# Gates of a gated delta rule block: softplus and beta on ScalarE, GpSimd work in finer pieces, new orders on every engine

## The chip, the cores and the metric

The kernel runs on all 8 cores of one Trainium2 chip. Each core computes 128 of the 1,024 rows of the output. The metric is the device time in microseconds (us) of the slowest core. The engines are named as the profile names them: PE is TensorE (matrix products), PEld its weight load, DVE is VectorE, ACT is ScalarE, POOL is GpSimd, and SP is SyncE, which here only issues DMAs.

## The reference, cut to what matters

One block: a layer norm with modulation, a gated delta rule attention, a residual, then a second layer norm and a mixture of 16 experts (top 4) with a shared expert. What this case touches is the attention part:

```python
mod = silu(c) @ wmod                         # six rows: sa, ca, ga, sb, cb, gb
ga, gb = sign(g) * max(abs(g), 0.25)         # the residual gates
h = layernorm(x) * (1 + ca) + sa
q, k, v, z = split(h @ W_qkvz); b, a = split(h @ W_ba)
q, k, v = silu(conv4(q, k, v))               # 16 key heads, 32 value heads, 128 wide
beta = sigmoid(b)
g = -exp(A_log) * softplus(a + dt_bias); alpha = exp(g)
for t in tokens:                             # per value head, S is 128 x 128
    S = S * alpha[t]; v_new = (v[t] - S.T @ k[t]) * beta[t]
    S = S + outer(k[t], v_new); o[t] = S.T @ q[t]
og = rms(o * silu(z)) * norm_w
x = x + ga * (og @ W_out); x = x + gb * ffn(layernorm(x) * (1 + cb) + sb)
```

## The kernel before

**Tiling.** A core holds 1,024 tokens: its own 128 and the 896 ahead of them, in 8 chunks of 128. The heads go in 16 pairs; pair n is one key head with its two value heads. So a pair has 16 units (2 heads by 8 chunks), each with a 128 x 128 lower triangular matrix that has to be inverted.

**The head of the program.** Rows are normed (DVE), turned (PE) and modulated to `hT`; `L595` projects `b` and `a`. The gates come next: DVE adds the bias and forms minus the absolute value (`gates`, L1189 to L1194), ACT takes three exponentials (`exps`, L913 to L917), DVE computes beta as a reciprocal (`beta`, L1227 to L1230) and log(1+e^y) by a series of 17 instructions (`softplus`, L1209 to L1222), ACT the exponential `decay` (L920), PE turns it (`decays_turned`, L649), DVE multiplies it up along the tokens (`products`, L1235 to L1243), and SP sends it to DRAM. `residual_gates` (L1199 to L1203) is the clamp of `ga` and `gb` on DVE. `tables` (L1248, L1250) writes per-chunk factors.

**One pair.** SP loads its weights (`wq`); ACT rounds them (`round`, L927), POOL subtracts to get the low part (`split`, L1479), PE projects keys and values in six matmuls per half (`k`, `v0`, `v1`, L610), ACT copies them out (L939, L940), DVE does the convolutions (L1260, L1298), ACT the silu and the squares, PE the norms (`nk`, L672) and key products (`kk`, L680), ACT scales them (L960). DVE scans the decays (`decays`, L1173, four pieces), POOL multiplies them into the products (`triangle`, L1487, two pieces). SP writes the 16 x 16 diagonal blocks out and loads them laid out anew (`gather`, `blocks_in`), DVE inverts them (`substitute`, L1325 to L1335), SP places them back (`blocks_out`, `scatter`), and levels of small products on PE with copies on ACT build the whole inverse (`turn`, `y0`, `u0`, `y1`, `u1`, `z0`, `zt`, `t1`). `g`, then the recurrence over the chunks: `gr` (PE, L798), `st` (DVE, L1377), `ks` (PE, L805), `r` (DVE, L1363), seven times. `qs`, `pu`, `o1`, `o2`, `squares`, `scale`, `ot`, `wo` and `acc` form the output.

**What sets the order.** Every engine runs a fixed list. `order()` sorts the steps by 100 n plus a number from a table of its engine (`PE_SLOTS`, `ACT_SLOTS`, `DVE_SLOTS`, `POOL_SLOTS`, `SP_SLOTS`), with own numbers for pairs 0, 1, 14 and 15. So three pairs are in work at a time: while pair n - 2 runs its recurrence, pair n - 1 is inverted and pair n is projected. An engine never passes over a step that waits. Semaphores tie the lists together; PSUM banks go round in two rings (banks 0 and 1, banks 2 to 4), so a fill waits until the bank's last content was copied out.

After pair 15 come the second norm and the experts.

## Time and profile before

| | |
|---|---|
| Time, median of 3 runs | 791.72 us (791.27 to 795.84) |
| The profiled execution's own time | 792.96 us |
| Its span, slowest core (core 5) | 791.2 us |
| Spans of the 8 cores | 775.2, 781.2, 783.1, 784.3, 781.6, 791.2, 787.8, 779.1 us |
| PE, DVE, ACT, POOL busy on core 5 | 716.5, 636.1, 615.1, 197.3 us |
| The steady part, about 127 to 625 us | PE is busy 38.44 of each 40 us |

A row of the order of time gives the start from the span's beginning, the busy time, the engine, the line and the operation; what stands in brackets is the time that the engine sat idle before it and who ended that. PE is at work nearly all the time in the steady part, and has its long waits in the first 130 us and the last 150 us.

### The profile page before, as it was taken

The page shows a single profiled execution, that of the slowest core. Times are in us where ns is not written, and L with a number is a line of the kernel's source. Part 1 is how long each engine was busy: PE and PEld are TensorE (multiplying, and loading weights), DVE is VectorE, ACT ScalarE, POOL GpSimd, SP SyncE. Part 2 cuts the span into 40 slices and gives each one's busy share as a digit, 9 for nine tenths or more (in the row PEclk, how much of TensorE's full clock was granted, in tenths as well). Part 3 has the DMA queues.
Part 4 walks back from the last instruction along what each step waited for, and adds up shares of the span by engine and source line. Part 5 has one row for each costly group of instructions (what it writes and reads, how often), then busy time and mean ns, then how long its engine had stood idle before and what let it go on. Part 6 is the DMA issues. An engine that isn't in the chain of part 4 may idle for free.

```text
span 791.2 us, 28940 instructions; the slowest of 8 cores (775.2 to 791.2 us)
## 1 busy us (share of the span) xinstructions
PE 716.5 (91%) x12092; PEld 620.9 (78%) x12092; DVE 636.1 (80%) x1669; ACT 615.1 (78%) x1563; POOL 197.3 (25%) x136
## 2 busy tenths in 40 slices
PE   8655899999999999999999999999999998899797
PEld 7644668887888788888888878888888888788587
DVE  4888777988898988898989888888888877753545
ACT  0453888998999899999999979898989888574131
POOL 1004222232332233232323232424141413010100
PEclk9785789999999999999999999999999989886989
DMA  6121322232313040404040403132313120101920
GB/s 183 50 68 20 116 68 57 54 84 52 100 29 110 16 122 17 122 16 122 17 122 17 121 17 101 38 97 47 100 33 106 24 74 9 47 7 44 271 93 7
DMA packets 112082, 55.34 MB, mean 70 GB/s; under 512 B 81712, under 2 KB 105648, under 8 KB 109904
## 3 DMA queue, kind: packets, MB, share of 16 engines
q1 hardware_dynamic: 111952, 53.50, 25.3%
q8 instruction: 95, 1.56, 0.8%
q14 instruction: 35, 0.29, 0.1%
HBM read 49.01 MB, written 4.46 MB: 68 GB/s over the span
## 4 chain that ended last, share of the span: by engine, by line
PE 51%; ACT 20%; DVE 18%; issue 8%; DMA 1%; SPq 1%; POOL 0%; DVEq 0%; ACTq 0%
PE bank L610 11%; PE bank L805 6%; PE bank L620 6%; PE bank L798 6%; DVE cacc L1260 5%; DVE lt L1173 4%; PE bank L774 3%; PE bank L763 3%; ACT xf L1033 2%; ACT xf L1013 2%; PE bank L865 2%; PE bank L690 2%; PE bank L835 2%; ACT xpad L939 2%; ACT km L1005 2%
## 5 line engine op out<-in xcount | busy, mean ns | idle before, releaser
L1298 DVE SCALAR_TENSOR_TENSOR cacc<-xpad,cw,cacc 128x1024 f32<-128x1024 f32 x96 | 127.3, 1326 | 0.2
L1487 POOL TENSOR_TENSOR am<-am,lt 128x1024 f32<-128x1024 f32 x32 | 82.2, 2573 | 120.9 <-DVE lt L1173 87.2
L1363 DVE SCALAR_TENSOR_TENSOR rr<-bank,tab,vp 128x128 f32<-128x128 f32 x224 | 68.4, 344 | 33.4 <-PE bank L805 31.9
L610 PE MATMUL bank<-h_hi,w_hi 128*128 128x512 f32 x192 | 73.7, 468 | 14.6 <-POOL w_lo L1479 10.3
L939 ACT ACTIVATE xpad<-bank 128x512 f32<-128x512 f32 x96 | 58.9, 613 | 29.8 <-PE bank L610 29.1
L960 ACT ACTIVATE am<-bank,sj 128x128 f32<-128x128 f32 x256 | 71.4, 420 | 13.5 <-DVE sj L1280 9.7
L805 PE MATMUL bank<-st,kT 128*128 128x128 f32 x448 | 79.7, 301 | 2.1 <-DVE st L1377 1.9
L798 PE MATMUL bank<-rr,gk 128*128 128x128 f32 x384 | 70.3, 308 | 9.6 <-DVE rr L1363 9.5
L1173 DVE TENSOR_TENSOR_SCAN lt<-lt,cst 128x512 f32<-128x512 f32 x64 | 74.7, 1206 | 0.2 <-DMA lt<-decays 0.2
L798 PEld LDWEIGHTS bank<-rr,gk 128*128 128x128 f32 x384 | 57.0, 201 | 21.0 <-DVE rr L1363 14.9
L1377 DVE SCALAR_TENSOR_TENSOR st<-st,tab,bank 128x128 f32<-128x128 f32 x192 | 58.7, 343 | 17.9 <-PE bank L798 16.5
L1491 POOL TENSOR_TENSOR nk<-nk,half 128x8 f32<-128x8 f32 x16 | 26.3, 1646 | 186.2 <-DVE nk L1313 186.2
L1005 ACT ACTIVATE km<-bank,wl 128x128 f32<-128x128 f32 x224 | 67.7, 432 | 5.4 <-PE bank L722 5.1
L805 PEld LDWEIGHTS bank<-st,kT 128*128 128x128 f32 x448 | 64.1, 199 | 8.8 <-DVE st L1377 2.9
L940 ACT ACTIVATE cacc<-bank,cw 128x512 f32<-128x512 f32 x96 | 67.7, 705 | 0.1
L774 PE MATMUL bank<-km,xf 128*128 128x128 f32 x448 | 62.6, 287 | 3.4 <-ACT xf L1044 3.4
L610 PE MATMUL bank<-h_lo,w_hi 128*128 128x512 f32 x192 | 64.8, 421 | 0.0
L610 PE MATMUL bank<-h_hi,w_lo 128*128 128x512 f32 x192 | 64.0, 416 | 0.0
L774 PEld LDWEIGHTS bank<-km,xf 128*128 128x128 f32 x448 | 55.1, 195 | 10.3 <-issue 5.2
L1260 DVE SCALAR_TENSOR_TENSOR cacc<-xpad,cw,cacc 128x1024 f32<-128x1024 f32 x48 | 61.5, 1282 | 1.6 <-ACT cacc L940 0.5
L1499 POOL TENSOR_SCALAR ss<-ss 128x2 f32<-128x2 f32 x16 | 15.5, 966 | 176.3 <-ACT uu L1067 176.3
L1013 ACT ACTIVATE xf<-xc 32x256 f32<-32x256 f32 x128 | 52.7, 412 | 5.3 <-DVE xc L1346 4.0
(223 smaller groups left out, 1711.9 us busy)
## 6 DMA issues: line engine op xcount, KB each, us to landing
lt<-decays SPq DMA_DIRECT2D x16, 1024.0 KB, 5.1
wq<-in_L_attn_W_qkvz SPq DMA_DIRECT2D x16, 768.0 KB, 5.0
wo<-in_L_attn_W_out SPq DMA_DIRECT2D x16, 256.0 KB, 2.9
diagonal_blocks<-am SPq DMA_DIRECT2D x128, 16.0 KB, 1.7
nt<-diagonal_blocks SPq DMA_DIRECT2D x16, 128.0 KB, 2.0
block_inverses<-xg SPq DMA_DIRECT2D x16, 128.0 KB, 1.7
xd<-block_inverses SPq DMA_DIRECT2D x128, 16.0 KB, 2.1
am<-in_L_ffn_we SPq DMA_DIRECT2D x2, 1024.0 KB, 9.4
```

Source lines behind the costliest of these rows:

```text
L610: last = PE.matmul(b[:, :], w[:, k, col - KCOL:col - KCOL + 128], h[:, k, 512 * q:512 * (q + 1)], start=(i == 0), stop=(i == len(parts) - 1))
L774: last = PE.matmul(b[:, C * (u % 4):C * (u % 4 + 1)], xf[:, u, :], km[:, u, :], start=True, stop=True)
L798: PE.matmul(STEP[h][:, C:2 * C], gk[n % 2][:, NC * h + c, :], rr[:, h, :] if c else vp[n % 2][:, c, h, :], start=True, stop=True).then_inc ...
L805: PE.matmul(STEP[h][:, 0:C], keys[:, c, :], st[:, h, :], start=True, stop=True).then_inc(ks_full.sem, 1)
L939: A(xpad[t][:, 3 + 512 * j:3 + 512 * (j + 1)], b, ACT.Copy)
L960: last = A(am[n % 2][:, NC * h + c, :], b[:, C * i:C * (i + 1)], ACT.Copy, scale=sj[:, h, c:c + 1])
L1005: last = A(km[:, NC * h + c, :], b[:, C * (c % 4):C * (c % 4 + 1)], ACT.Copy, scale=wl[n % 2][:, h, c:c + 1])
L1013: last = A(xf[p:p + QB, group(j), p:p + QB], xc[p:p + QB, group(j), :], ACT.Copy)
L1173: V.tensor_tensor_scan(d, d, cst[:, C_ID:C_ID + 512], 0.0, ALU.mult, ALU.add).then_inc(lt_ready.sem, 1)
L1260: V.scalar_tensor_tensor(out=cacc[0][:, :], in0=xpad[0][:, j:j + T], scalar=taps[:, 0, j:j + 1], in1=cacc[0][:, :], op0=ALU.mult, op1=ALU. ...
L1298: V.scalar_tensor_tensor(out=cacc[1 + h][:, :], in0=xpad[1 + h][:, j:j + T], scalar=taps[:, 2 + h, j:j + 1], in1=cacc[1 + h][:, :], op0=AL ...
L1487: P.tensor_tensor(own, own, decay, ALU.mult).then_inc(am_ready.sem, 1)
```

## The change

- Beta and softplus leave DVE. ACT takes the exponentials as before (that of `b` now straight from PSUM), then `logs`: ln(1 + x) of two of them, then `beta` as exp(-ln(1 + e^-b)), written to its table. DVE keeps one maximum, one addition and one product.
- `round` of pair 0 stands ahead of the exponentials on ACT.
- The residual gates: ACT copies their rows out of PSUM (`gate_copy`); DVE clamps them during the recurrence of pair 0, in two tiles of their own.
- `tables` is written by ACT in place of DVE.
- POOL: `split` in two pieces (keys, then values), `triangle` in four, and `wl` moves from DVE to POOL.
- All five tables of numbers are new.

```diff
-    "gate_rows": (-379.5,), "decays_turned": (-319,), "products_turned": (3,), "k": (47.5, 61), "v0": (69, 70.5),
+    "gate_rows": (-830.5,), "decays_turned": (-293,), "products_turned": (-65,), "k": (45, 58), "v0": (69.5, 72),
...
-    "gates": (-682,), "residual_gates": (-184.5,), "softplus": (-292, -243, -195), "beta": (-592.5,),
+    "gates": (-489,), "residual_gates": (310,), "softplus": (-378,), "products": (-373,),
...
-    "split": (198,), "triangle": (273.5, 281.5), "roots": (309,), "scale": (519.5,), "split@0": (-114,),
+    "split": (210.5, 220.5), "triangle": (265, 266.5, 267.5, 276.5), "roots": (345.5,), "scale": (561,),
...
-        split = counted("weights_split", 1)
+        split = counted("weights_split", 2)
...
-        am_ready = counted("triangles_ready", 2)
+        am_ready = counted("triangles_ready", 4)
...
-        sign = yc[:, 0:8, :].rearrange("p a b -> p (a b)")
-        mag = yc[:, 8:16, :].rearrange("p a b -> p (a b)")
+        sign, mag = sb("sign", [128, 2 * D]), sb("mag", [128, 2 * D])
...
                 elif name == "decays_turned":
                     pe.wait_ge(flag("alpha_ready"), 1)
-                    pe.wait_ge(flag("b_copied"), 1)
+                    pe.wait_ge(flag("exp_ready"), 3)
                     pe.wait_ge(flag("mods_stored"), 1)
...
                 elif name == "products_turned":
                     pe.wait_ge(flag("products_ready"), 1)
-                    pe.wait_ge(flag("gates_stored"), 1)
+                    pe.wait_ge(flag("gates_copied"), 1)
...
                 elif name in ("k", "v0", "v1"):
                     b = fill(n, name, j)
-                    split.need(pe, n, 1)
+                    split.need(pe, n, 1 if name == "k" else 2)
...
@@ -913,8 +925,32 @@
                     A(tmp[2], tmp[1], ACT.Exp).then_inc(flag("exp_ready"), 1)
                     act.wait_ge(flag("gates_loaded"), 32)
                     A(tmp[6][:, 0:NH], alg, ACT.Exp).then_inc(flag("exp_ready"), 1)
-                    act.wait_ge(flag("b_copied"), 1)
-                    A(tmp[7], tmp[5], ACT.Exp, scale=-1.0).then_inc(flag("exp_ready"), 1)
+                    A(by_head(tmp[7]), ba[:, :, :, 0, :], ACT.Exp, scale=-1.0).then_inc(flag("exp_ready"), 1)
+                elif name == "logs":
+                    act.wait_ge(flag("consts_loaded"), 16)
+                    act.wait_ge(flag("exp_ready"), 3)
+                    A(tmp[2], tmp[2], ACT.Ln, bias=ones).then_inc(flag("logs_ready"), 1)
+                    A(tmp[7], tmp[7], ACT.Ln, bias=ones).then_inc(flag("logs_ready"), 1)
+                elif name == "beta":
+                    act.wait_ge(flag("logs_ready"), 2)
+                    for r in range(2):
+                        last = A(table(2)[:, :, r, :], heads_first(tmp[7])[:, :, r, :], ACT.Exp, scale=-1.0)
+                    last.then_inc(flag("beta_stored"), 1)
+                elif name == "gate_copy":
+                    act.wait_ge(flag("gate_rows"), 1)
+                    A(gate[:, :, :].rearrange("p a b -> p (a b)"), GATEB[:, :], ACT.Copy).then_inc(flag("gates_copied"), 1)
+                elif name == "tables":
+                    act.wait_ge(flag("products_turned"), 1)
+                    eb = heads_first(bank[6][:, 0:NC * NH])
+                    for r in range(2):
+                        A(table(0)[:, :, r, :], eb[:, :, r, :], ACT.Copy, scale=-1.0)
+                    act.wait_ge(flag("last_spread"), 16)
+                    A(table(1), lastb.rearrange("p (g r c) -> p g r c", g=NP, r=2), ACT.Copy).then_inc(
+                        flag("tables_ready"), 1)
                 elif name == "decay":
                     act.wait_ge(flag("g_ready"), 1)
                     A(tmp[3], tmp[4], ACT.Exp, scale=-1.0).then_inc(flag("alpha_ready"), 1)
...
-                    split.need(act, n - 1, 1)
+                    split.need(act, n - 1, 2)
...
-            aa, neg, y, gg, bb = tmp[0], tmp[1], tmp[2], tmp[4], tmp[5]
...
+            aa, neg, logs, gg = tmp[0], tmp[1], tmp[2], tmp[4]
...
@@ -1191,44 +1215,25 @@
                                          bc(dtb.unsqueeze(1), [128, NC, NH]), ALU.add))
                     then(V.tensor_scalar(neg, aa, -1.0, None, ALU.mult))
                     V.tensor_tensor(neg, aa, neg, ALU.min).then_inc(flag("neg_abs_ready"), 1)
-                    V.tensor_copy(by_head(bb), ba[:, :, :, 0, :]).then_inc(flag("b_copied"), 1)
+                    dve.wait_ge(flag("neg_abs_ready"), 1)
+                    then(V.tensor_scalar(aa, aa, 0.0, None, ALU.max))
                 elif name == "residual_gates":
-                    dve.wait_ge(flag("gate_rows"), 1)
+                    dve.wait_ge(flag("gates_copied"), 1)
...
                 elif name == "softplus":
-                    if j == 0:
-                        dve.wait_ge(flag("exp_ready"), 3)
-                        then(V.tensor_scalar(den, y, 2.0, None, ALU.add))
-                        then(V.reciprocal(den, den))
-                        then(V.tensor_tensor(y, y, den, ALU.mult))
-                        then(V.tensor_tensor(s2, y, y, ALU.mult))
-                    elif j == 1:
-                        then(V.tensor_scalar(den, s2, 1.0 / 19, None, ALU.mult))
-                        for k in range(8, 0, -1):
-                            then(V.scalar_tensor_tensor(out=den, in0=den, scalar=1.0 / (2 * k + 1), in1=s2, op0=ALU.add,
-                                                        op1=ALU.mult))
-                    else:
-                        then(V.scalar_tensor_tensor(out=den, in0=den, scalar=1.0, in1=y, op0=ALU.add, op1=ALU.mult))
-                        then(V.tensor_scalar(aa, aa, 0.0, None, ALU.max))
-                        then(V.scalar_tensor_tensor(out=aa, in0=den, scalar=2.0, in1=aa, op0=ALU.mult, op1=ALU.add))
-                        V.tensor_tensor(gg.rearrange("p (c h) -> p c h", c=NC), aa.rearrange("p (c h) -> p c h", c=NC),
-                                        bc(tmp[6][:, 0:NH].unsqueeze(1), [128, NC, NH]), ALU.mult).then_inc(flag("g_ready"), 1)
-                elif name == "beta":
-                    dve.wait_ge(flag("exp_ready"), 3)
-                    then(V.tensor_scalar(bb, tmp[7], 1.0, None, ALU.add))
-                    then(V.reciprocal(bb, bb))
-                    for r in range(2):
-                        last = V.tensor_copy(table(2)[:, :, r, :], heads_first(bb)[:, :, r, :])
-                    last.then_inc(flag("beta_stored"), 1)
+                    dve.wait_ge(flag("logs_ready"), 1)
+                    dve.wait_ge(flag("exp_ready"), 2)
+                    then(V.tensor_tensor(aa, aa, logs, ALU.add))
+                    V.tensor_tensor(gg.rearrange("p (c h) -> p c h", c=NC), aa.rearrange("p (c h) -> p c h", c=NC),
+                                    bc(tmp[6][:, 0:NH].unsqueeze(1), [128, NC, NH]), ALU.mult).then_inc(flag("g_ready"), 1)
...
-                elif name == "tables":
-                    dve.wait_ge(flag("products_turned"), 1)
-                    eb = heads_first(bank[6][:, 0:NC * NH])
-                    for r in range(2):
-                        V.tensor_scalar(table(0)[:, :, r, :], eb[:, :, r, :], -1.0, None, ALU.mult)
-                    dve.wait_ge(flag("last_spread"), 16)
-                    V.tensor_copy(table(1), lastb.rearrange("p (g r c) -> p g r c", g=NP, r=2)).then_inc(
-                        flag("tables_ready"), 1)
-                    dve.wait_ge(flag("tables_ready"), 1)
-                    dve.wait_ge(flag("consts_loaded"), 16)
...
-                elif name == "wl":
-                    sj_ready.need(dve, n, 1)
-                    lt_ready.need(dve, n, 4)
-                    km_done.need(dve, n - 2, 4)
-                    V.tensor_tensor(wl[n % 2][:, :, :], sj[:, :, :], lt[:, :, C - 1].rearrange("p (h c) -> p h c", h=2),
-                                    ALU.mult).then_inc(wl_ready.sem, 1)
...
@@ -1356,6 +1344,8 @@
                     c = j + 1
                     if c == 1:
+                        if n == 0:
+                            dve.wait_ge(flag("tables_ready"), 1)
                         vp_done.need(dve, n, 4)
                         pu_full.need(dve, n - 1, 1)
                     for h in range(2):
...
+            dve.wait_ge(flag("gates_stored"), 1)
...
@@ -1476,15 +1467,24 @@
                 if name == "split":
                     hi_ready.need(pool, n, 1)
-                    P.tensor_tensor(w_lo[:, :, :], wq[n % 2][:, :, KCOL:ZCOL], w_hi[:, :, :], ALU.subtract).then_inc(
-                        split.sem, 1)
+                    lo, hi = ((0, 128), (128, 384))[j]
+                    P.tensor_tensor(w_lo[:, :, lo:hi], wq[n % 2][:, :, KCOL + lo:KCOL + hi], w_hi[:, :, lo:hi],
+                                    ALU.subtract).then_inc(split.sem, 1)
                 elif name == "triangle":
+                    q, h = j // 2, j % 2
+                    lt_ready.need(pool, n, 2 * h + q + 1)
+                    kk_copied.need(pool, n, j + 1)
+                    units = slice(NC * h + 4 * q, NC * h + 4 * q + 4)
+                    P.tensor_tensor(am[n % 2][:, units, :], am[n % 2][:, units, :], lt[:, units, :],
+                                    ALU.mult).then_inc(am_ready.sem, 1)
+                elif name == "wl":
+                    sj_ready.need(pool, n, 1)
                     lt_ready.need(pool, n, 4)
-                    kk_copied.need(pool, n, 2 * j + 2)
-                    own = am[n % 2][:, :, :].rearrange("p (h c) i -> p h c i", h=2)[:, :, 4 * j:4 * j + 4, :]
-                    decay = lt[:, :, :].rearrange("p (h c) i -> p h c i", h=2)[:, :, 4 * j:4 * j + 4, :]
-                    P.tensor_tensor(own, own, decay, ALU.mult).then_inc(am_ready.sem, 1)
+                    km_done.need(pool, n - 2, 4)
+                    P.tensor_tensor(wl[n % 2][:, :, :], sj[:, :, :], lt[:, :, C - 1].rearrange("p (h c) -> p h c", h=2),
+                                    ALU.mult).then_inc(wl_ready.sem, 1)
```

The order as built. ScalarE at the head of the program; before, from the copy of the own rows to the copies of the first projections:

```order
L896 ACTIVATE h_own<-vp1 128x262
L913 ACT_TABLE_LOAD
L913 ACTIVATE gk0<-gk0 128x256
L915 ACTIVATE gk0<-xt 128x32
L917 ACTIVATE gk0<-gk0 128x256
L927 ACTIVATE w_hi<-wq0 128x768
```

Now:

```order
L908 ACTIVATE h_own<-vp1 128x262
L963 ACTIVATE w_hi<-wq0 128x768
L925 ACT_TABLE_LOAD
L925 ACTIVATE gk0<-gk0 128x256
L927 ACTIVATE gk0<-xt 128x32
L928 ACTIVATE gk0<-bank4 128x256
L933 ACT_TABLE_LOAD
L933 ACTIVATE gk0<-gk0,cst 128x256
L934 ACTIVATE gk0<-gk0,cst 128x256
L939 ACT_TABLE_LOAD
L939 ACTIVATE tab<-gk0 128x16x8 x2
L956 ACTIVATE gk0<-gk0 128x256
```

The rounding (`w_hi`) is first. Two table loads and five activations stand between the exponentials and the copies of the first projections.

GpSimd, pairs 0 and 1, before:

```order
L1479 TENSOR_TENSOR w_lo<-wq,w_hi 128x768
L1487 TENSOR_TENSOR am<-am,lt 128x2x512 x2
L1479 TENSOR_TENSOR w_lo<-wq,w_hi 128x768
L1491 TENSOR_TENSOR nk<-nk,half 128x8
L1492 TENSOR_TENSOR nk<-nk,half 128x1
```

Now:

```order
L1471 TENSOR_TENSOR w_lo<-wq,w_hi 128x2x128
L1471 TENSOR_TENSOR w_lo<-wq,w_hi 128x2x256
L1479 TENSOR_TENSOR am<-am,lt 128x512 x4
L1486 TENSOR_TENSOR wl<-sj,lt 128x16
L1471 TENSOR_TENSOR w_lo<-wq,w_hi 128x2x128
L1471 TENSOR_TENSOR w_lo<-wq,w_hi 128x2x256
L1491 TENSOR_TENSOR nk<-nk,half 128x8
L1492 TENSOR_TENSOR nk<-nk,half 128x1
L1479 TENSOR_TENSOR am<-am,lt 128x512 x4
```

Each large instruction is in two pieces, and a small one (`wl`) follows the triangles, ahead of the next pair's split.

VectorE in the steady part, from the scans of pair 9's decays (the recurrence is that of pair 7, the transposes pair 8's), before:

```order
L1173 SCALAR_TENSOR_TENSOR lt<-lt,cst 128x512 x3
L1269 TENSOR_SCALAR nk1<-bank0 128x8
L1375 COPY st<-bank5 128x128
L1375 COPY st<-bank6 128x128
L1272 RECIPROCAL nk1<-nk1 128x8
L1342 STREAM_TRANSPOSE xc<-xd 128x256
L1280 TENSOR_TENSOR sj<-tab,nk1 128x16
L1298 SCALAR_TENSOR_TENSOR cacc1<-xpad1,cw0,cacc1 128x1024
L1173 SCALAR_TENSOR_TENSOR lt<-lt,cst 128x512
L1363 SCALAR_TENSOR_TENSOR rr<-bank5,tab,vp0 128x128
L1363 SCALAR_TENSOR_TENSOR rr<-bank6,tab,vp0 128x128
```

Now:

```order
L1197 SCALAR_TENSOR_TENSOR lt<-lt,cst 128x512 x3
L1264 TENSOR_SCALAR nk1<-bank0 128x8
L1267 RECIPROCAL nk1<-nk1 128x8
L1275 TENSOR_TENSOR sj<-tab,nk1 128x16
L1365 COPY st<-bank5 128x128
L1365 COPY st<-bank6 128x128
L1330 STREAM_TRANSPOSE xc<-xd 128x256
L1286 SCALAR_TENSOR_TENSOR cacc1<-xpad1,cw0,cacc1 128x1024
L1353 SCALAR_TENSOR_TENSOR rr<-bank5,tab,vp0 128x128
L1353 SCALAR_TENSOR_TENSOR rr<-bank6,tab,vp0 128x128
L1367 SCALAR_TENSOR_TENSOR st<-st,tab,bank5 128x128
L1367 SCALAR_TENSOR_TENSOR st<-st,tab,bank6 128x128
```

The three small instructions of the key norms now stand together ahead of `st`, and the fourth scan comes after the first `rr` and the second `st`.

## Rows read from the trace of the kernel before

**Rows 1.** The page, part 1: busy time and share of the span by engine.

```profile
PE 716.5 (91%) x12092; PEld 620.9 (78%) x12092; DVE 636.1 (80%) x1669; ACT 615.1 (78%) x1563; POOL 197.3 (25%) x136
```

**Rows 2.** Busy time by stretch: window, PE, PEld, DVE, ACT, POOL, clock, DMA share, GB/s.

```profile
60.00:80.00 20.00, 11.96 (x36) 9.05 (x37) 16.44 (x39) 7.67 (x20) 8.60 (x5) 0.59 0.15 38
300.00:340.00 40.00, 38.44 (x735) 33.45 (x733) 35.56 (x94) 36.91 (x98) 12.91 (x9) 1.00 0.26 68
```

**Rows 3.** DMA queue of SyncE in order of time: start, duration, line, transfer.

```profile
317.28 0.34 SPq L459 DMA_DIRECT2D lt<-decays  x1
...
357.31 0.34 SPq L459 DMA_DIRECT2D lt<-decays  x1
```

**Rows 4.** VectorE in order of time, 28 to 50 us: start, us, line, operation.

```profile
29.92 0.29 DVE L1227 TENSOR_SCALAR gk<-gk 128x256 f32<-128x256 f32 x1 [0.57 <-ACT gk L917]
...
40.99 0.42 DVE L1222 TENSOR_TENSOR gk<-gk 128x256 f32<-128x256 f32 x1
...
43.84 0.69 DVE L1203 SCALAR_TENSOR_TENSOR gate<-yc 128x512 f32<-128x512 f32 x1
44.45 1.27 DVE L1235 COPY km<-bank 32x512 f32<-32x512 f32 x2
```

**Rows 5.** ScalarE in order of time, 24 to 42 us: start, us, line, operation.

```profile
24.95 1.28 ACT L913 ACT_TABLE_LOAD   x1
29.04 0.42 ACT L913 ACTIVATE gk<-gk 128x256 f32<-128x256 f32 x1 [2.81 <-DVE gk L1193]
...
29.79 0.83 ACT L927 ACTIVATE w_hi<-wq 128x768 fp32r<-128x768 f32 x1
35.59 0.60 ACT L939 ACTIVATE xpad<-bank 128x512 f32<-128x512 f32 x1 [4.98 <-PE bank L610]
36.09 0.68 ACT L940 ACTIVATE cacc<-bank,cw 128x512 f32<-128x512 f32 x1
```

**Rows 6.** GpSimd in order of time, 30 to 68 us.

```profile
30.69 1.80 POOL L1479 TENSOR_TENSOR w_lo<-wq,w_hi 128x768 fp32r<-128x768 f32 x1 [13.35 <-ACT w_hi L927]
61.33 4.64 POOL L1487 TENSOR_TENSOR am<-am,lt 128x1024 f32<-128x1024 f32 x2 [28.84 <-DVE lt L1173]
65.94 1.84 POOL L1479 TENSOR_TENSOR w_lo<-wq,w_hi 128x768 fp32r<-128x768 f32 x1
```

**Rows 7.** TensorE in order of time, 30 to 44 us.

```profile
32.55 1.22 PE L610 MATMUL bank<-h_hi,w_hi 128*128 128x512 f32 x2 [6.11 <-POOL w_lo L1479]
...
41.21 0.73 PE L610 MATMUL bank<-h_hi,w_hi 128*128 128x512 f32 x2 [0.67 <-ACT cacc L940]
...
42.71 1.04 PE L649 MATMUL bank<-cst,gk 128*32 128x128 f32 x8
```

**Rows 8.** VectorE in order of time, 56 to 92 us.

```profile
56.69 4.57 DVE L1173 TENSOR_TENSOR_SCAN lt<-lt,cst 128x512 f32<-128x512 f32 x4 [0.23 <-DMA lt<-decays]
...
74.46 0.28 DVE L1325 TENSOR_SCALAR xg<-nt 128x256 f32<-128x256 f32 x1
...
91.53 0.74 DVE L1342 STREAM_TRANSPOSE xc<-xd 128x256 f32<-128x256 f32 x2
```

**Rows 9.** DMA queue of SyncE, 65 to 88 us, first pair's blocks.

```profile
66.00 3.75 SPq L471 DMA_DIRECT2D diagonal_blocks<-am  x8
71.03 0.34 SPq L478 DMA_DIRECT2D nt<-diagonal_blocks  x1
```

**Rows 10.** Page part 6: kilobytes each, median us from issue to landing.

```profile
wq<-in_L_attn_W_qkvz SPq DMA_DIRECT2D x16, 768.0 KB, 5.0
...
nt<-diagonal_blocks SPq DMA_DIRECT2D x16, 128.0 KB, 2.0
```

**Rows 11.** TensorE's waits in one steady period: in total, times, longest.

```profile
PE bank L798 <- DVE rr L1363: 0.7, 2, 0.4
```

**Rows 12.** ScalarE in order of time within that period.

```profile
307.98 0.28 ACT L967 ACTIVATE xq<-bank 128x131 f32<-128x131 f32 x1 [0.43 <-PE bank L690]
...
309.59 0.77 ACT L1027 ACTIVATE yc<-bank 32x256 f32<-32x256 f32 x2
```

51 lines of the change are left out of this document (26 added, 25 removed), and 177 rows, old and new, of tables (ACT_SLOTS, DVE_SLOTS, PE_SLOTS, POOL_SLOTS).

## Prediction

> **What bounds the kernel now.** I read the page first: TensorE is busy 716.5 us of a span of 791.2 [rows 1], ScalarE and VectorE about 80%. The table by stretch then shows two kernels in one. In the steady part TensorE works 38.44 of 40.00 us at a granted clock of 1.00 [rows 2], and the DMA queue issues the same transfer 40.03 us apart [rows 3]; twelve such periods take some 490 us, and all that an order can save in one is the 1.6 us that TensorE is idle. From 60 to 80 us TensorE is busy only 11.96 of 20 us, at a clock of 0.59, while VectorE is busy 16.44 [rows 2]. So the first 130 us are bound by one long chain, and there a shorter chain is worth its full length. I followed that chain in the order of time, engine by engine. The reader should see in it that VectorE runs without a gap from 29.92 to past 44.45 [rows 4], that ScalarE and TensorE wait meanwhile (4.98 us ahead of the first copy [rows 5], 6.11 us ahead of the first projection [rows 7]), and that everything behind is passed on at the same distance.
>
> **Part 1: the gates leave VectorE.** VectorE spends 29.92 to 41.41 on beta and the series, then until 44.53 on the residual gates, and only then copies the turned decays (44.45) [rows 4]. Now, on ScalarE:
> - The three exponentials start at 29.04 as before and end at about 29.9 (the next activation started at 29.79 [rows 5]).
> - A table load of 1.28 [rows 5] ends at 31.2; two logarithms at 0.42, the price of the exponential of the same size [rows 5], end at 32.0; a second load at 33.3; beta in two half-size pieces, 0.3 each, and `decay`, 0.42, at 34.4. VectorE's two instructions (0.42 each, as L1222 [rows 4]) fit under the second load.
> - Then ScalarE copies the two first halves of v0. One half took 35.59 to 36.77, 1.18 [rows 5]; two end at 36.8. The second v-projection of TensorE (`v1`) needs that bank; it takes 1.5 at full clock (41.21 to 42.71, six matmuls [rows 7]), at most 3.0 at half, and the turned decays behind it take 1.04 [rows 7]. VectorE can start its copies at 39.3, up to 41.
>
> Against 44.45 that is 5.2 us, at worst 3.5. The copies of the keys and the convolutions come behind at this distance.
>
> The order shows a load ahead of the logarithms and one ahead of beta, and both lie on this path, since ScalarE's copies wait behind them. The Trainium skill, in "ScalarE: Activation LUTs", section "Table sets: the hidden batching unit", says that one shipped set holds exp and ln together, so that going from one to the other needs no load. By that rule the part would save 7.8 us instead of 5.2; the built order does not follow it, and I take 5.2.
>
> **Part 2: the rounding moves up.** `round` and `split` of pair 0 no longer stand behind the exponentials. ScalarE is free at 24.95 [rows 5], rounding is 0.83, the split 1.80 [rows 6]: TensorE's first projection can start at 27.7, not 32.55 [rows 7]. Alone this buys nothing, because the bank copies wait for ScalarE until 34.4; it is what lets part 1 count in full.
>
> **Part 3: finer triangles.** GpSimd started them at 61.33, when the four scans of 4.57 us from 56.69 [rows 8] were done, and ended at 65.97 [rows 6]. The key products are scaled earlier by part 1, and the scans start when `sj` is there, some 4.3 us earlier (one convolution now stands ahead of it): 52.4 to 57.0. A quarter triangle needs its own scan and its own copies; the third scan (55.8) releases the second quarter, and three quarters at 4.64/4 = 1.16 end at 59.3. So the gather leaves at 59.4 in place of 66.00, the load of the blocks at 64.4 in place of 71.03 [rows 9], landing 2.0 later [rows 10]. VectorE, whose `tables` copies went to ScalarE, has its convolutions done by then: the substitution starts at about 67.0, where it was 74.46 [rows 8]. **That is 7.4 us.** The output weights now stand ahead of the blocks' load in SP's list; their issue, under 0.5 us, hides beneath the landing of the gather.
>
> **Part 4: the second pair.** Its key norm factors `sj` now stand behind the first `turn` (91.53 before [rows 8]), which waits for the scatter. SP now issues the third pair's weights ahead of that scatter: four issues, 1.9 us by the rate of [rows 9] (eight in 3.75), and 768 KB with 5.0 us to landing [rows 10]. By my sum the scatter lands at 82.7 and `turn` is wanted at 83.2 (91.53 less the gain and the issue); `sj` comes 1.3 us late, of which 0.7 reaches ScalarE. I take 0.3 us of the gain as lost here, the middle between nothing and 0.7. Net for the head: 7.4 - 0.3, **-7.1 us**, with bounds of -3.5 (cold clock in part 1 and a late scatter) and -9.
>
> **Part 5: the residual gates** now take VectorE's time in pair 0's recurrence: five instructions, some 2.9 us, between `st` and `r`, of which VectorE's idle time in a period (40.00 - 35.56 = 4.4 us, [rows 2]) takes back a part. Nothing to 2.9; I take **+1.5**, the middle, because TensorE's next matmul there waits for `r`.
>
> **Part 6: the steady order.** Three places. (a) The fourth scan, 1.14 us, now stands behind the first `r`; TensorE waited 0.7 in two waits for `r` [rows 11]: a gain of 0.4. (b) The key norms stand ahead of `st` and wait for GpSimd's `scale`: the first state product is 0.3 later. (c) The second half of `u1` moves ahead of `ks` and the key projection on TensorE. It needs ScalarE's copy of `y1`. ScalarE starts the gate copies at 307.98, after a wait of 0.43, and has `y1` out at 310.36 [rows 12]; TensorE would want it some 0.8 earlier. The stall is 0.8, but `gr` and `kq` behind it waited 0.5 anyway: +0.3 net. Finer triangles let the blocks go 2 us sooner, which nothing there waits for. By this -0.4 for (a) and +0.3 for (c) leave -0.1, with (b) hidden behind the earlier scan's end; I take -0.1, twelve times: **-1.2 us**. The ends are -0.4 a period if (c) is hidden too, -5 us, and +1.3 a period, +16 us, if (a) brings nothing and (b) (0.3), the stall of (c) (0.8) and a wait for the queries (0.2, my estimate) show in full.
>
> **Part 7: the end.** Pair 15's inverse is interleaved earlier with pair 14's recurrence, its `wl` stands on GpSimd behind a `scale`, and two copies behind `zt`. I found no wait longer than those before: 0, within 3 either way.
>
> **The sum.** The profiled execution took 792.96 us, 1.24 above the median of 791.72. 792.96 - 7.1 + 1.5 - 1.2 = 786.2; less 1.24: **785.0 us**, 0.85% faster. About 1%, 7.9 us, is what a measurement of this kernel can tell from no change, so the boundary is at 783.8.
>
> **The rivals.**
> - **More than forecast.** The head's 7.4 stands and the steady order saves 0.4 to 0.5 a period: 778 us. For it: VectorE and TensorE each have idle time that nothing forces. Against: the chain from the last `ks` over the convolutions to the key norms is unchanged and fills that stretch. Chance 0.20, all of it faster.
> - **The second pair gives it back.** A scatter that queues behind the 768 KB lands up to 4 us later than summed, and `turn` with `sj` behind it is late. 789 us. The Trainium skill, in "DMA: Bandwidth & Descriptors", section "Two DMAs through the same engine are not ordered", says that descriptors of one queue start in order, which is this case. For it: both go through one queue; against: 8 small transfers issued one by one need 3.7 us [rows 9] anyway. Chance 0.14, same.
> - **Slower: `u1` stalls TensorE each period.** The mechanism of (c), not absorbed: at 0.6 us a period the twelve periods cost the 7.1 of the head, and from there on the kernel is slower. With all of its upper end, +1.3 a period in place of -0.1: 785.0 + 12 x 1.4 = 802 us. For it: the wait is longer than any in [rows 11]. Against: what follows waited before. Chance 0.12, of it 0.09 slower and 0.03 same.
> - **The change hardly reaches the chain**, because TensorE's clock is low where its projections are brought forward: 788 us. Chance 0.06, same.
>
> The forecast has the rest, 0.48, within 780 to 789, of it 0.23 under 783.8 and 0.25 above. Faster 0.20 + 0.23 = 0.43, same 0.25 + 0.14 + 0.03 + 0.06 = 0.48, slower 0.09. The range that leaves out the extremes of the first and the third rival is 775 to 794.
>
> **What would show it.** `decays_turned` on TensorE at 38 to 40 us instead of 42.7, VectorE's products from about 39 and the substitution from about 67; triangles ended by 60; the same transfer 39.6 to 40.4 us apart in the steady part; a wait of TensorE for `y1` of 0.5 to 1 us per period. Wrong would be: a substitution that starts after 70, a period beyond 40.6, or a first copy by ScalarE after 36.

## The result: slower by 1.2%

The changed kernel takes 801.04 us, the kernel before 791.5 (medians of four runs each): ratio 1.0121, 95% interval 1.0082 to 1.016. The forecast was 785.0 us within 775 to 794, so the time lies outside the range and on the other side. Now and then an execution is a few per cent slower with a lower granted clock on four of the cores; the ratios leave these out, and of the traces only that of e11 is one. The page of the changed kernel begins with its slowest core; the columns are those of [rows 1]:

```profile
span 799.9 us, 29023 instructions; the slowest of 8 cores (787.8 to 799.9 us)
PE 718.7 (90%) x12092; PEld 618.9 (77%) x12092; DVE 632.8 (79%) x1631; ACT 624.3 (78%) x1573; POOL 231.6 (29%) x200
```

Read with [rows 1], VectorE gave work away (636.1 to 632.8 us), ScalarE took it, and GpSimd is busy 34 us longer. A core's span varies by 15 us with the clock that it is granted, so I read landmarks on all eight cores and took their mean: VectorE's first copy of the products, its reciprocal of the key norms of pairs 0 to 3, SyncE's store of pair 12's inverse, and the end (us from the start; differences to before in brackets; "old middle" is the seventh experiment, e7).

| landmark | before | changed | old middle |
|---|---|---|---|
| products | 42.58 | 39.83 (-2.75) | 38.93 (-3.65) |
| key norms, pair 0 | 54.43 | 51.42 (-3.01) | 50.52 (-3.91) |
| substitution, pair 0 | 73.16 | 71.53 (-1.63) | 71.04 (-2.12) |
| key norms, pair 2 | 125.08 | 125.26 (+0.18) | 126.59 (+1.51) |
| key norms, pair 3 | 165.21 | 171.39 (+6.18) | 167.39 (+2.18) |
| inverse, pair 12 | 560.88 | 575.82 (+14.94) | 560.71 (-0.17) |
| end | 782.94 | 792.50 (+9.56) | 778.23 (-4.71) |

So the head gains up to 3 us and has lost them by the third pair; the period after that costs 6 us; the ten periods after it cost 8.8, or 0.9 each; and the last pairs give back 5.4. The landmarks of the head need care: the changed kernel and the ten experiments that have its lists unchanged up to the first substitution give 38.9 to 40.8 for the products and 70.9 to 73.1 for the substitution. So the 3.65 of the old middle can't be told from the 2.75 of the changed kernel, and on the mean of these eleven the head gains 2.5 us at the products and 1.1 at the substitution over the two kernels with the old head (before and e4).

**The head.** VectorE in order of time on the slowest core, beside [rows 4, 8]:

```profile
33.15 0.42 DVE L1235 TENSOR_TENSOR gk<-gk 128x256 f32<-128x256 f32 x1
41.98 1.28 DVE L1240 COPY km<-bank 32x512 f32<-32x512 f32 x2 [8.40 <-PE bank L661]
...
54.93 5.59 DVE L1197 TENSOR_TENSOR_SCAN lt<-lt,cst 128x512 f32<-128x512 f32 x4
60.44 4.42 DVE L1286 SCALAR_TENSOR_TENSOR cacc<-xpad,cw,cacc 128x1024 f32<-128x1024 f32 x2
...
73.58 0.29 DVE L1313 TENSOR_SCALAR xg<-nt 128x256 f32<-128x256 f32 x1 [1.84 <-DMA nt<-diagonal_blocks]
```

VectorE is done with the gates at 33.6 and then idle for 8.40 us: it waits for TensorE's turned decays. TensorE, in order of time:

```profile
36.46 0.73 PE L622 MATMUL bank<-h_hi,w_hi 128*128 128x512 f32 x2 [2.52 <-ACT cacc L976]
...
38.35 1.05 PE L622 MATMUL bank<-h_hi,w_hi 128*128 128x512 f32 x2
...
40.91 1.04 PE L661 MATMUL bank<-cst,gk 128*32 128x128 f32 x8
```

Behind a wait of 2.52 come two projections of six matmuls, `k` at 36.46 and `v1` at 38.35, before the decays at 40.91. Two matmuls take 0.63 (the first two of a projection 0.73) where the clock is full and 1.05 here, so the two projections last 4.45 us in place of 3.0. The table by stretch has the granted clock (the third column from the end) at 0.58 from 37 to 40:

```profile
34.00:37.00 3.00, 0.54 (x2) 0.49 (x3) 0.00 (x0) 2.99 (x8) 0.00 (x0) 1.00 0.00 0
37.00:40.00 3.00, 3.00 (x9) 2.35 (x8) 0.00 (x0) 1.65 (x3) 0.00 (x0) 0.58 0.00 0
```

GpSimd's triangles, which before took 4.64 for all [rows 6]:

```profile
56.70 1.62 POOL L1479 TENSOR_TENSOR am<-am,lt 128x512 f32<-128x512 f32 x1 [28.84 <-ACT am L996]
59.48 6.50 POOL L1479 TENSOR_TENSOR am<-am,lt 128x512 f32<-128x512 f32 x3 [1.16 <-DVE lt L1197]
```

They start 4.6 us earlier than before and end at the same moment (65.98, before 65.97). The cause is in the single instructions. A quarter takes 1.62 to 2.24, where the shortest in this trace takes 1.26; VectorE's two convolutions beside them take 2.23 and 2.28 instead of 1.27. Of the four scans three take 1.19 to 1.22, as before, and one 2.22:

```profile
57.17 2.22 DVE L1197 TENSOR_TENSOR_SCAN lt<-lt,cst 128x512 f32<-128x512 f32 x1
```

GpSimd's first quarter had begun at 56.70 and ended at 58.32: the scan is longer by about what was left of it. Before, VectorE was idle for the first 2.79 of the 4.64 us of the triangles.

**The second pair.** SyncE now issues weights ahead of the scatter of pair 0's inverse, and the key norm factors `sj` of pair 1 stand behind `turn` on VectorE. What VectorE and ScalarE waited for there (core 1; before, the first was 0.04 on the mean of the cores and the second was not there):

```profile
DVE xc L1330 <- DMA xd<-block_inverses: 1.6, 1, 1.6
ACT am L996 <- DVE sj L1275: 2.8, 1, 2.8
```

From pair 1's key norms to pair 2's the changed kernel takes 39.0 us on the mean, before 36.6.

**The period behind the head.** VectorE, pair 0's recurrence:

```profile
134.89 0.67 DVE L1224 TENSOR_SCALAR sign<-gate 128x512 f32<-128x512 f32 x1
...
138.19 1.70 DVE L1228 SCALAR_TENSOR_TENSOR gate<-sign,mag 128x512 f32<-128x512 f32 x1
139.81 0.59 DVE L1353 SCALAR_TENSOR_TENSOR rr<-bank,tab,vp 128x128 f32<-128x128 f32 x2
```

The residual gates take 4.9 us there (the same five instructions take 2.67 on every core of e7, where they run elsewhere and nothing stretches them; here GpSimd works beside them for 3.1 us), and TensorE waits for `rr` behind them:

```profile
140.21 1.22 PE L810 MATMUL bank<-rr,gk 128*128 128x128 f32 x4 [2.15 <-DVE rr L1353]
```

Over the eight cores this wait is 0 to 2.6 us, 1.2 on the mean. It is only a part of the 6 us. Between the key norms of pairs 2 and 3 TensorE is idle 4.8 us on the mean of the cores (1.1 before) and busy 2.3 us longer at a mean granted clock of 0.96 (0.99 before); its other new waits are 1.6 for `st`, 0.9 of the kind that the profile calls issue, and 0.6 for the squares.

**The steady part.** One period of the slowest core by stretch, and what TensorE waited for in it (in total, times, longest), beside [rows 2, 11]:

```profile
367.98:409.63 41.65, 40.01 (x736) 34.42 (x735) 36.08 (x93) 37.71 (x96) 14.68 (x13) 0.96 0.26 66
```

```profile
PE bank L756 <- ACT km L1041: 0.6, 1, 0.6
PE bank L684 <- ACT sq_k L985: 0.4, 1, 0.4
PE bank L817 <- DVE st L1365: 0.4, 1, 0.4
```

The two waits for `rr` of [rows 11] are gone, a wait of 0.6 ahead of `u1` (L756) is new. In this period the listed waits sum to 1.4 us, to 1.6 before, and TensorE is busy 40.01 for the work that took 38.44. The next rows tell why (the same core by single microseconds):

```profile
399.98:400.98 1.00, 0.49 (x32) 0.38 (x24) 1.00 (x4) 1.00 (x4) 0.00 (x0) 1.00 0.00 0
400.98:401.98 1.00, 0.82 (x57) 0.71 (x60) 1.00 (x2) 0.94 (x4) 0.00 (x0) 1.00 0.46 129
401.98:402.98 1.00, 1.00 (x51) 0.96 (x49) 0.62 (x2) 0.98 (x3) 0.00 (x0) 0.86 0.75 258
402.98:403.98 1.00, 1.00 (x5) 0.90 (x5) 0.34 (x2) 0.95 (x4) 0.00 (x0) 0.50 0.07 23
```

TensorE waits for `u1`, and then the clock is at its lower level, 1.2 instead of 2.4 GHz, for 3.4 us, until 406. Over eight periods of each core (64 in all, from the fourth pair on) this is the picture:

| | median period | below clock 0.985 | mean, clock full | mean, clock low |
|---|---|---|---|---|
| before | 40.03 | 8 of 64 | 40.27 | 42.76 |
| changed | 41.28 | 31 of 64 | 40.85 | 42.34 |

About 0.6 of the period's loss is there at a full clock too, 0.4 comes from falls of the clock in half of the periods instead of an eighth. The means over the same 64 periods say where TensorE's time goes (us per period; waits over 0.1 us; e2, e4 and e7 are experiments below):

| | before | changed | e2 | e4 | e7 |
|---|---|---|---|---|---|
| length | 40.58 | 41.57 | 41.16 | 40.86 | 40.33 |
| TensorE busy | 38.74 | 39.20 | 38.71 | 38.73 | 38.63 |
| TensorE idle | 1.84 | 2.37 | 2.46 | 2.13 | 1.70 |
| of it for `km`, ahead of `u1` | 0 | 0.61 | 0.61 | 0.61 | 0 |
| of it "issue" | 0.26 | 0.61 | 0.64 | 0.24 | 0.04 |
| of it for `st` | 0.10 | 0.39 | 0.38 | 0.10 | 0.05 |
| of it for `rr` | 0.66 | 0.04 | 0.10 | 0.35 | 0.73 |
| at the lower clock | 0.43 | 1.97 | 1.01 | 0.05 | 0.05 |

So of the 0.99 us that a period is longer, 0.53 is idle time (0.61 for `km`, 0.35 issue and 0.29 for `st`, less the 0.62 for `rr` and other small ones) and 0.46 is the same work done more slowly.

The issue waits stand in no list of semaphores: the profile names nothing that they wait for. In the changed kernel they stand at the same places of the same pairs on the three cores whose rows I compared. Two such places, the first two lines and the last two, each on cores 0 and 1:

```profile
257.79 0.43 PE L632 MATMUL bank<-yc,xd 32*32 32x16 f32 x30 [0.87 <-issue]
264.96 0.43 PE L632 MATMUL bank<-yc,xd 32*32 32x16 f32 x30 [1.05 <-issue]
465.85 0.37 PE L632 MATMUL bank<-yc,xd 32*32 32x16 f32 x23 [1.59 <-issue]
477.33 0.37 PE L632 MATMUL bank<-yc,xd 32*32 32x16 f32 x23 [1.69 <-issue]
```

From 195 to 560 us they sum to 4.3 to 5.4 us a core, 4.9 on the mean of the eight, before to 2.4 and in e7 to 0.4. The clock falls with them too: of its 37 falls in the 64 periods of the changed kernel 19 come right behind the wait ahead of `u1`, 15 behind an issue wait and 3 behind neither.

### The profile page after: what moved, and what is told of

Same layout as the page of the kernel before. It is cut to its first block, busy times and chain, and to the rows that moved or that the text cites. A ratio compares the mean times of both kernels' runs of the same rounds, so it can differ in the third digit from the quotient of the medians.

```text
span 799.9 us, 29023 instructions; the slowest of 8 cores (787.8 to 799.9 us)
## 1 busy us (share of the span) xinstructions
PE 718.7 (90%) x12092; PEld 618.9 (77%) x12092; DVE 632.8 (79%) x1631; ACT 624.3 (78%) x1573; POOL 231.6 (29%) x200
## 4 chain that ended last, share of the span: by engine, by line
PE 53%; DVE 18%; ACT 15%; issue 7%; DMA 4%; SPq 2%; POOL 1%; ACTq 0%; DVEq 0%; POOLq 0%
PE bank L622 14%; PE bank L817 6%; PE bank L632 6%; PE bank L810 5%; DVE cacc L1255 5%; DVE lt L1197 4%; PE bank L775 3%; PE bank L786 3%; PE bank L877 2%; PE bank L692 2%; PE bank L847 2%; DVE rr L1353 2%; ACT km L1041 2%; POOL am L1479 1%; PE bank L702 1%
## 5 line engine op out<-in xcount | busy, mean ns | idle before, releaser
L1479 POOL TENSOR_TENSOR am<-am,lt 128x512 f32<-128x512 f32 x64 | 111.6, 1768 | 97.6 <-ACT am L996 92.9
L1286 DVE SCALAR_TENSOR_TENSOR cacc<-xpad,cw,cacc 128x1024 f32<-128x1024 f32 x96 | 130.2, 1358 | 1.1 <-ACT cacc L976 0.9
L622 PE MATMUL bank<-h_hi,w_hi 128*128 128x512 f32 x192 | 75.5, 477 | 10.4 <-POOL w_lo L1471 6.5
L1197 DVE TENSOR_TENSOR_SCAN lt<-lt,cst 128x512 f32<-128x512 f32 x64 | 81.2, 1310 | 1.9 <-DMA lt<-decays 1.9
L810 PE MATMUL bank<-rr,gk 128*128 128x128 f32 x384 | 67.9, 300 | 7.6 <-DVE rr L1353 7.5
L1041 ACT ACTIVATE km<-bank,wl 128x128 f32<-128x128 f32 x224 | 65.8, 395 | 4.2 <-PE bank L734 4.0
L622 PE MATMUL bank<-h_lo,w_hi 128*128 128x512 f32 x192 | 67.1, 433 | 0.0
L622 PE MATMUL bank<-h_hi,w_lo 128*128 128x512 f32 x192 | 66.7, 432 | 0.0
L810 PEld LDWEIGHTS bank<-rr,gk 128*128 128x128 f32 x384 | 53.4, 196 | 13.6 <-DVE rr L1353 9.9
L1255 DVE SCALAR_TENSOR_TENSOR cacc<-xpad,cw,cacc 128x1024 f32<-128x1024 f32 x48 | 61.5, 1281 | 1.1
```

The source lines that it names most:

```text
L622: last = PE.matmul(b[:, :], w[:, k, col - KCOL:col - KCOL + 128], h[:, k, 512 * q:512 * (q + 1)], start=(i == 0), stop=(i == len(parts) - 1))
L810: PE.matmul(STEP[h][:, C:2 * C], gk[n % 2][:, NC * h + c, :], rr[:, h, :] if c else vp[n % 2][:, c, h, :], start=True, stop=True).then_inc ...
L1041: last = A(km[:, NC * h + c, :], b[:, C * (c % 4):C * (c % 4 + 1)], ACT.Copy, scale=wl[n % 2][:, h, c:c + 1])
L1197: V.tensor_tensor_scan(d, d, cst[:, C_ID:C_ID + 512], 0.0, ALU.mult, ALU.add).then_inc(lt_ready.sem, 1)
L1255: V.scalar_tensor_tensor(out=cacc[0][:, :], in0=xpad[0][:, j:j + T], scalar=taps[:, 0, j:j + 1], in1=cacc[0][:, :], op0=ALU.mult, op1=ALU. ...
L1286: V.scalar_tensor_tensor(out=cacc[1 + h][:, :], in0=xpad[1 + h][:, j:j + T], scalar=taps[:, 2 + h, j:j + 1], in1=cacc[1 + h][:, :], op0=AL ...
```

## The experiments

Ratios are to the kernel before on the same chip; the changed kernel itself has 1.0121.

**One wait, one step.** TensorE fills three banks in turn. With the second half of `kt` (kt1) earlier, u1.0 falls on the bank that kt1 had, and ScalarE frees that only with its last copy of `kt` (km, L1041, 400.13 to 401.03). That was my first theory. Four kernels, each one step of the table:

```diff
 PE_SLOTS (steady entries), changed kernel
-    "kt": (215.5, 228)        "u1": (240.5, 244)
+    "kt": (215.5, 233)                                # e1: kt1 behind ks3
+                              "u1": (240.5, 248)      # e2: u1.1 behind ks4, k0
+    "kt": (215.5, 233)        "u1": (240.5, 248)      # e3
 PE_SLOTS, kernel before
-    "kt": (212, 239.5)
+    "kt": (212, 234.5)                                # e4: kt1 ahead of wo, y1.0
```

> The changed kernel with one step moved on TensorE: the second half of kt stands again behind the fourth ks, as before the change; u1.1 stays ahead of ks. Theory (bank): the 0.61 us wait of TensorE ahead of u1.0 in every period is for the bank that ScalarE's third and fourth copies of kt free; it and the fall of the clock behind it go. Quiet period 40.1 instead of 40.6, twelve periods shorter by about 1 us each: 790 us, 0.987 of the changed kernel, equal to the kernel before within 1%. Rival (u1.1 stalls, as predicted under (c)): the wait is for y1's copy and stays; 800 us. Rival (GpSimd's finer triangles slow VectorE in the steady part): no order of TensorE matters; 800 us.

> The changed kernel with one other step moved on TensorE: the second half of u1 stands again behind ks and the key projection; kt stays early. Theory (bank): the 0.61 us wait ahead of u1.0 stays, only the smaller one ahead of u1.1 (under 0.3) goes: 799 us. Rival (u1.1 stalls): about 1 us a period comes back, 790 us. Rival (triangles): 800 us.

> Both steps moved back. Theory (bank): as the run with kt alone, or 1 us better: 789 us, and TensorE's wait for km ahead of u1.0 is gone in every period. Rival (triangles, or VectorE's order): 800 us.

> The kernel before, with the one step put where the change has it: the second half of kt ahead of wo and y1.0 on TensorE, from the first steady pair on. Theory (bank): a wait of 0.5 to 0.6 us ahead of u1.0 appears in every period and the clock falls in more of them; 798 us, 1.008 of the kernel before. Rivals (u1.1, triangles): nothing beyond 0.2 us a period, 792 us.

Measured: 1.0476 (1.0378 to 1.0575), 1.0011 (0.9985 to 1.0038), 1.0388 (1.033 to 1.0446) and 1.0043 (1.0001 to 1.0084). Moving kt1 back on TensorE alone made it much worse. ScalarE's list had been moved to match: its copy kt2 stands ahead of those of `v1` and `y1`, and it now waits for a product that comes later. TensorE's wait in e1:

```profile
PE bank L756 <- ACT km L1041: 1.7, 1, 1.7
```

The move into the kernel before (e4) shows the wait as the bank theory says, 0.6 where none was:

```profile
PE bank L744 <- ACT km L1005: 0.6, 1, 0.6
```

Its median period is 40.50 (40.03 before), and only 1 of 64 periods has a low clock. So the bank wait is real and costs 0.5 us in the median period. It does not by itself bring the clock down. With u1.1 moved back (e2) the wait of 0.6 stays, and yet this run gained most of the loss: 18 of 64 low periods instead of 31, and of the 19 falls behind the wait ahead of `u1` none is left (16 of its 18 falls come behind an issue wait). My expectation (799 us) missed that, and the rival, that u1.1 is what counts, came nearer with 790. The difference is in the microsecond behind the wait; core 2 of e2, by stretch:

```profile
385.60:386.60 1.00, 0.40 (x26) 0.28 (x18) 1.00 (x5) 0.98 (x5) 0.00 (x0) 1.00 0.01 2
386.60:387.60 1.00, 0.99 (x51) 0.95 (x52) 1.00 (x2) 0.96 (x3) 0.00 (x0) 1.00 0.48 131
```

TensorE is at work on `ks` in it; in the changed kernel it has a second, short pause there, because u1.1 waits for the copy of `y1`. The pause stands in all 64 periods of the changed kernel and the clock falls behind it in 19, so it is what e2 took away, but it does not say when the clock falls.

**ScalarE in step.**

```diff
 e5: e1, and ACT_SLOTS  -"kt": (217, 221.5, 232, 247.5)  +"kt": (217, 221.5, 240, 247.5)
 e6: e5, and PE_SLOTS   -"u1": (240.5, 244)              +"u1": (240.5, 248)
```

> The changed kernel with the second half of kt moved behind the fourth ks on TensorE and, this time on ScalarE too, its first copy (kt2) behind the copies of v1 and y1.0, as before the change; u1.1 stays early. Theory (bank): with ScalarE in step, the 0.61 us wait ahead of u1.0 goes and nothing takes its place but u1.1's own, up to 0.4; quiet period 40.2, 793 us. Rival (only u1.1 counts): quiet period stays 40.6, 800 us.

> As the run before, and the second half of u1 behind ks and the key projection as well. Theory (bank and u1.1 add up): quiet period 40.0, 788 us, 6 us below the changed kernel with u1.1 alone moved back (795). Rival (u1.1 alone): 795 us, quiet period 40.5.

Measured: 1.0102 (1.0041 to 1.0163) and 1.0158 (1.0098 to 1.0217); neither came back. In e5 the wait for `km` ahead of `u1` is longer, 1.0, since ScalarE now copies kt1 later still and u1.1 falls on its bank (read from the two lists, not tested alone); in e6 it is gone, and the next engine in line shows, VectorE with `rr`:

```profile
PE bank L756 <- ACT km L1041: 1.0, 1, 1.0
```

```profile
PE bank L810 <- DVE rr L1353: 0.8, 1, 0.8
```

No single step of TensorE is the cause. The bank theory is right on one wait and fails on the sum.

**The order of the middle.** In e7 every step between the slots 260 and 1430 stands in the order of the kernel before, on five engines (GpSimd's pieces stay fine, `wl` behind the fourth); heads and tails are the change's. In e9 that holds for TensorE and ScalarE alone, in e10 for VectorE too; in e12 to the end of the program. One step has a place of its own: in e7 VectorE clamps the residual gates among the convolutions of pair 1, between 99 and 115 us, and no longer in pair 0's recurrence. So it does in e10, e12, e14 and e16, but not in e9. One period of TensorE's list:

```diff
-gr2 u0.0 u0.1 ks2 v1.1 kt1 gr3 wo y1.0 ks3 qz gr4 y1.1 u1.0 u1.1 ks4 k0 z0 gr5 kq k1
+gr2 u0.0 ks2 v1.1 u0.1 gr3 wo y1.0 ks3 kt1 qz gr4 y1.1 u1.0 k0 ks4 u1.1 z0 gr5 k1 kq
```

> The changed kernel's first two pairs and last two as they are, and between them (from the second pair's recurrence to the next to last pair) every engine's steps in the order of the kernel before, with GpSimd's pieces fine. Theory (the loss is in the order of the middle): periods of 40.0, quiet, the stretch from the second to the third pair's inverse 40 us as before; 786 us. Rival (finer triangles collide with VectorE and cost in every period): periods of 40.5 stay, 795 us.

> As the run with every engine's old order in the middle (783 us), but only TensorE and ScalarE have the old order there; VectorE, GpSimd and SyncE keep the new one. Theory (banks: TensorE and ScalarE out of step): nearly all comes back, quiet period 40.2 to 40.4, 785 us. Rival (VectorE's new order, fourth scan and key norms, holds TensorE's r and st): quiet period 41 or more, 795 us or above.

> Old order in the middle on TensorE, ScalarE and VectorE; GpSimd's split behind the triangles and SyncE's transfers as in the change. Theory: GpSimd and SyncE do not matter: within 3 us of the run with all five old, 783 to 786. Rival (late wl on GpSimd or weights issued early cost): 790 us or above.

> The changed kernel's order up to the second pair, from there to the end the order of the kernel before on every engine (the last two pairs too). Theory (the change's last pairs gain 5 us, its head nothing): 788 us, with the end 100 us behind the issue of the last inverse instead of 95. Rival (the head's gain shows once the middle is mended): 783 us.

Measured: e7 783.37 us, 0.9888 (0.9808 to 0.9967), and again as e16 784.84 us, 0.9894 (0.9853 to 0.9934); e9 1.0391 (1.032 to 1.0462); e10 0.9923 (0.9876 to 0.9971); e12 0.9982 (0.9937 to 1.0027). A period of e7, and what TensorE waited for:

```profile
268.70:308.80 40.10, 38.48 (x736) 33.44 (x734) 35.91 (x93) 36.94 (x96) 14.44 (x12) 1.00 0.25 68
```

```profile
PE bank L1033 <- DVE rr L1576: 0.7, 2, 0.4
PE bank L907 <- ACT sq_k L1208: 0.4, 1, 0.4
```

The waits of [rows 11] are back, the median period is 40.22, one of 64 is low. The order of the middle, the place of the residual gates with it, is worth 2.3% of the time, against the change, and with it undone the rest of the change beats the kernel before by 1.1%. e9 against e10 shows that VectorE's list must move with the other two: TensorE and ScalarE in the old order against VectorE in the new lose more than the changed kernel does. In e9 TensorE waits 0.9 us a period for VectorE's transposes and 0.9 for `rr`, on the mean of 64. GpSimd's and SyncE's lists count for little. e12 against e7 puts the gain at the end in the last pairs: from the inverse of pair 15 to the end 99.3 us with the old order, 95.2 with the new, 100.3 before and 94.7 in the changed kernel.

**The triangles.**

```diff
 e8:
-    lt_ready.need(pool, n, 2 * h + q + 1)   # four pieces, 128x512
+    if j % 2 == 0: return
+    lt_ready.need(pool, n, 4)               # two pieces, 128x1024
 e11:
-    P.tensor_tensor(am[n % 2][:, units, :], am[n % 2][:, units, :], lt[:, units, :],
+    P.tensor_tensor(am[n % 2][:, units, 0:16], am[n % 2][:, units, 0:16], lt[:, units, 0:16],
```

> The changed kernel with the triangles in two pieces of 128x1024 as before, each behind the fourth scan, in place of four of 128x512. Theory (VectorE and GpSimd slow each other): the head gains nothing from the fine pieces, so the substitution of the first pair starts within 0.5 us of the changed kernel's (71.5 on the mean of the cores), and in the steady part nothing changes; 801 us. Rival (fine pieces help the head, as predicted in part 3): the substitution starts 3 to 5 us later and the time is 804 us. Rival (fine pieces cost in every period): 795 us.

> The changed kernel, but each triangle multiplies only the first 16 of its 128 columns, so GpSimd has hardly any of that work; the rest is left out and the output is not the reference's. Theory (VectorE and GpSimd slow each other while both run): in the first pair VectorE's four scans take 1.14 each instead of 1.40, its convolutions 1.27 instead of 2.2, and the substitution starts 5 us or more earlier; in the steady part the period falls by 0.3 or less. Rival (no such effect, the scans and convolutions are slow for another reason): their durations stay.

Measured: e8 1.0407 (1.0336 to 1.0478). The substitution starts at 71.84 on the mean, inside the 70.9 to 73.1 of the kernels with fine pieces, so in the head fine pieces bring nothing that shows, and not the 3 to 5 us of the rival. In the steady part they are needed: the new order has the fourth scan late, and a coarse piece waits for it, 5.9 us in a period of core 5:

```profile
POOL am L1481 <- DVE lt L1197: 5.9, 1, 5.9
```

Behind it the blocks come later, and TensorE waits 0.7 a period for `rr` where it waited 0.04. No theory had that. e11, which leaves out seven eighths of the multiplication: 0.9963 (0.9925 to 1.0001), the substitution at 68.11, 3.4 us earlier than in the changed kernel. VectorE beside thin triangles:

```profile
51.24 4.64 DVE L1197 TENSOR_TENSOR_SCAN lt<-lt,cst 128x512 f32<-128x512 f32 x4
55.81 2.53 DVE L1286 SCALAR_TENSOR_TENSOR cacc<-xpad,cw,cacc 128x1024 f32<-128x1024 f32 x2
```

The four scans take 4.64 in all, the two convolutions 2.53: beside full triangles it was 5.59 and 4.42. The 3.4 us are an upper bound for the collision, since GpSimd's own work has shrunk with it. In the steady part the wait of 0.6 ahead of `u1` and the periods stayed (medians of 40.9 to 41.6 on cores 4 to 7, in the changed kernel 41.1 to 41.3), so this collision is not the loss of the steady part. The gain grows to 5.4 us at pair 3's key norms. By the ratios e11 is 1.6% below the changed kernel, some 12 us; where the rest of it would come from isn't shown.

**The head, on the old middle.**

```diff
 e13, VectorE, pair 0:
-gates softplus products k_conv nk ... residual_gates (convolutions of pair 1)
+gates softplus products k_conv residual_gates nk ...
 e14, TensorE, pair 0 (ScalarE's copies in the same order):
-gate_rows k0 v1.0 decays_turned k1 v1.1
+gate_rows decays_turned k0 k1 v1.0 v1.1
 e15: both
```

> As the run with every engine's old order in the middle (783 us, 0.989 of the kernel before), and VectorE's residual gates moved from the first pair's recurrence into its idle stretch of 3.4 us ahead of the first pair's key norms. Theory (the residual gates cost there what they take): 1 to 3 us less, 781 us. Rival (VectorE's idle time in the period takes them in): no change, 783 us.

> As the run with the old order in the middle, and in the first pair TensorE turns the decays ahead of the first key projection and does both key projections ahead of the second value's; ScalarE copies in that order. Theory (the two projections ahead of decays_turned and the clock of 0.5 there are what part 1 missed): VectorE's products start about 5 us earlier (36 to 37 on the core where the clock is low), the first convolution of the keys 4 us earlier, the substitution 3 us earlier; 780 us. Rival (the head's gain is lost again by the third pair's inverse, as in the changed kernel): the substitution is earlier, the time 783 us.

> Both moves of the two runs before together, on the old order in the middle: if they add up, 778 us, 0.982 of the kernel before.

> The run with the old order in the middle once more, beside the three above on the same chip: 783 us, 0.989 of the kernel before.

Measured, on one chip: e13 781.81 us, 0.9869 (0.9793 to 0.9946); e14 782.61, 0.9873 (0.9795 to 0.9951); e15 780.59, 0.9854 (0.9774 to 0.9935); e16 784.84. The differences between them lie within the intervals, so I go by the landmarks. With the gates in the gap pair 3's key norms come at 163.92 instead of 167.27 (e16). That is not the price of the place where the change has the gates, as the expectation takes it: e16 has them among the convolutions of pair 1, and 3.0 of the 3.3 us are there at pair 2's key norms (123.53 instead of 126.56), ahead of pair 0's recurrence. VectorE in e16, core 2; TensorE then waits 1.9 us for the queries (`qT`), whose convolution (`cq`) stands behind the gates:

```profile
105.76 0.42 DVE L1447 TENSOR_SCALAR sign<-gate 128x512 f32<-128x512 f32 x1
...
107.74 0.69 DVE L1451 SCALAR_TENSOR_TENSOR gate<-sign,mag 128x512 f32<-128x512 f32 x1
108.35 0.35 DVE L1518 SCALAR_TENSOR_TENSOR cq<-xq,cw,cq 128x128 f32<-128x128 f32 x1
```

With the keys first the products come at 36.15 instead of 39.22 and the substitution at 69.66, earlier than in any kernel with the change's head (70.9 to 73.1), but pair 3's norms only 2.0 earlier; both together give 163.75, no more than the gates alone. e15 is the fastest kernel here, 1.5% below the one before; that it beats e7 isn't shown.

## Why the prediction was wrong

- **What bounds the kernel**: right. TensorE bounds the steady part and a chain the head, and an order's effect came out of 1.6 us of idle time. That this idle time could also grow dear through the clock had no term.
- **Part 1** (5.2 us, at worst 3.5) gave 2.75 at the products. Softplus and beta took what was summed: ScalarE's first copy starts at 35.26 on a core whose exponentials start 0.9 later than in [rows 5], summed 34.4. The two loads cost what I took, 1.28 each. The step that failed is the one behind it: I counted one projection ahead of the turned decays, 1.5 us, and two stand there in TensorE's list, 4.45 us, most of it at the lower clock. Since the first of the two can start on ScalarE's first copy, the second alone would cost 0.3; the other 1.4 are the clock. e14 takes both away and gets 3.1 back.
- **Part 3**, the step from 4.64/4, failed. The scans began at 54.9 where 52.4 was summed, which is part 1's miss again. The quarter's price came from a stretch where VectorE was mostly idle, and moving the triangles early put them beside its scans and convolutions: they ended at 65.98 and not at 59.3, and the gather left at 66.0 as before. Head: 7.4 summed, 1.6 measured at the substitution, at most 3.4 more without the collision (e11). The Trainium skill, in "SBUF — State Buffer", section "Who interferes with whom", says that VectorE and GpSimd share one pair of ports and that the one that finds it taken stands still. By that rule the trace agrees: the scan that starts at 57.17 takes 2.22 in place of 1.20, and GpSimd's piece, begun before it, ends at 58.32.
- **Part 4** (0.3 us lost in the second pair) was mis-sized, and the head's gain is lost in this stretch. With the weights issued ahead of it the scatter's last transfer is issued 0.3 us earlier than before, on the mean, though the inverse is stored 1.6 earlier; VectorE waits 1.4 for it ahead of `turn` (0.04 before), and ScalarE waits 2.7 us for `sj` behind that, where 0.7 was summed and it did not wait before. The stretch from pair 1's key norms to pair 2's grows by 2.5 us. That is the mechanism of the second rival. How much of it comes from there is not shown, as no run changes it alone; TensorE's mean granted clock is also lower there, 0.85 against 0.91.
- **Part 5** (+1.5, at most 2.9): the row that decided was at hand, TensorE's next matmul needs `rr`. TensorE's wait behind the gates is 1.2 on the mean, so the size was near; but five instructions summed at 2.9 take 2.7 to 5.5 there, 4.2 on the mean, beside GpSimd, and the period that holds them is 6 us longer. What the gates have of the rest isn't shown: no run moves them alone out of the recurrence.
- **Part 6** (-0.1 a period) measured +0.9, the largest miss. Of its places, (a) came true, the waits for `rr` went, and (b) showed as a wait of 0.4 for `st`. In (c) I had the right instruction but took its price as the wait alone and let waits behind it absorb it. kt1's move, which gives the bank wait of 0.6, I did not list at all, and neither the issue waits nor the clock had a term.
- **Part 7** (0, within 3) measured -5.4. e12 puts it in the order of the last pairs; which step gives it isn't shown.
- Of the signs that the prediction named for being wrong two came, a substitution after 70 (71.5) and a period beyond 40.6 (41.3). Twelve periods of 40.03 are 480 us and not 490; nothing in the sum uses it.
- The rival that came nearest is the third, `u1` stalls TensorE each period, at 12%: its 1.3 us a period against 0.9 measured, its 802 us against 801. Its mechanism is half of it. The stall is for a bank and then for `y1`, and 0.4 to 0.5 of the 0.9 to 1.0 us a period is the clock. The head's loss, which was to remain a gain of 7, and the tail's gain cancel by chance, so the match of 801 to 802 proves little.

**Open.** What the issue waits are: they stand at the same places on the cores compared, there are twice as many in the changed order as before and nearly none in e7, but no run here set apart what feeds TensorE. That they bring the clock down is argued from their place ahead of 15 falls; for the two waits at `u1` e2 shows it: without the second, none of the 19 falls is left.

## What to carry to other kernels

Price an instruction from a row with the same neighbour beside it: work that is moved into the shadow of VectorE on GpSimd pays there, and slows VectorE as well. Treat an order as one set over the engines: read which step frees the bank that a moved step falls on, and judge two lists together, since mending one half cost more than the fault. On a TensorE near its limit, count a new wait with what the clock does after it, and spread waits rather than put two side by side (e2).

## What the runs showed of the hardware

- VectorE and GpSimd together: a 128x1024 convolution takes 1.27 alone and 2.2 to 2.3 beside a multiply, a 128x512 scan 1.20 and 2.22, GpSimd's 128x512 multiply 1.26 and up to 2.24. VectorE's five instructions of the residual gates take 2.67 alone and up to 5.5.
- A wait of TensorE of 0.6 us with work behind it was followed by no fall of the clock in 64 periods each of e2 and e4. The same wait with a second short pause behind it was followed by 3.4 us at 1.2 GHz in 19 of 64 periods of the changed kernel, and by none in the other 45.
- TensorE has stalls of 0.9 to 1.7 us with no semaphore behind them, at the same places of the program on each core compared. They sum to 4.9 us of 365 in one order and to 0.4 in another.
